# A selective scan shared over three engines: state inputs and output products moved from VectorE to GpSimd and TensorE

### Which function is being tuned?

```python
x = x + attention(layernorm(x))          # 512 tokens, 256 columns, 16 heads
x = x + ffn(layernorm(x))                # ternary weights, 1024 hidden
x = x + mamba(layernorm(x))              # the change lies here
x = x + ffn(layernorm(x))

def mamba(inputs):                       # D_INNER 512 channels, 16 states
    x, res = split(inputs @ W_in)
    x = silu(depthwise_conv_same(x, K_conv) + b_conv)
    A = -exp(A_log)
    delta, B, C = split(inputs @ W_x)    # 64, 16 and 16 columns
    delta = softplus(delta @ W_dt + b_dt)
    # for each channel d and state n, over the tokens t:
    #   h[t] = exp(delta[t,d] * A[d,n]) * h[t-1] + delta[t,d] * x[t,d] * B[t,n]
    #   y[t,d] = sum over n of h[t] * C[t,n]
    y = (scan(...) + x * D) * silu(res)
    return y @ W_out + b_out
```

### What was edited?

Even and odd steps are now done in different ways.

- Even steps: GpSimd makes the inputs (from SBUF into SBUF) and, after the scan, the product with C. ScalarE writes the decays into one fixed pair of PSUM banks, so the decays of step i + 2 wait for the scan of step i. VectorE only scans, 128 x 1024 in one instruction.
- Odd steps: TensorE makes the inputs in PSUM. It multiplies a turned copy of delta x (tokens on partitions) by a diagonal matrix of B's values, four 128x128 matmuls for each channel tile, into one fixed pair of banks, so those of step i + 2 wait for the product of step i. VectorE scans in two halves, in place in PSUM, and multiplies by C in two halves.
- The diagonal matrices (four of 128x128 for each odd state) are made by ScalarE between the decays of the first pair, the first by VectorE; TensorE turns delta x, ScalarE copies it out.
- The sums of states, and the term with D, go through 64x64 quarters of the array: two matmuls for each tile, each with 64 rows and 64 columns. For odd tiles the two halves of the channels are swapped on the way, and the columns of the gate's weights and the rows of W_out are loaded to match.
- Only the even rows of B are spread by DMA. Convolution, step sizes, gates and output projection of the first pair are placed at other steps, and banks are assigned anew.

`POOL_CH` is empty, so branches on it do nothing.

```diff
...
-        decays = [decay[:, r, :, :] for r in range(RING)] + [
+        decays = [decay[:, r, :, :] for r in range(RING)]
+        states = [hst[:, r, :, :] for r in range(RING)]
+        held = xt16[:, :, :, :].rearrange("p a c n -> p (a c n)").bitcast(FP32).rearrange("p (e t) -> p e t", e=PD)
+        times_c = [chs[:, r, :, :] for r in range(RING)] + [
             kt[:, 4:8, :].rearrange("p h n -> p (h n)").bitcast(FP32).rearrange("p (e t) -> p e t", e=PD)]
-        states = [hst[:, r, :, :] for r in range(RING)] + [
-            xt16[:, :, :, :].rearrange("p a c n -> p (a c n)").bitcast(FP32).rearrange("p (e t) -> p e t", e=PD)]
-        DEEP = RING + 1
...
+        turned = [x[:, :, :] for x in (xa, xn)]
         LAST = PAIRS * NS - 1
...
-        early = chs[:, :, :, :].rearrange("p s e t -> p (s e) t")
+        early = times_c[RING - 1]
...
-        XDBL_BANK, X_BANK, Z_BANK, RES_BANK = 2, (3, 6, 7, 4), (5, 2, 3, 6), (5, 2, 7, 4)
-        CONV_BANK = (7, 4)
-        Y_BANK = (0, 1, 3, 6)
+        PE_SLOT, POOL_SLOT = 0, 2
+        XDBL_BANK, B_BANK, X_BANK, Z_BANK, RES_BANK = 2, 3, (6, 7, 6, 7), (4, 5, 6, 7), (6, 7, 6, 7)
+        CONV_BANK = (6, 7)
+        TURN_BANK = (4, 6)
+        Y_BANK = (4, 5, 6, 7)
...
+        def decay_in(i):
+            return decays[i // 2 % RING] if on_pe(i) else ps[:, POOL_SLOT:POOL_SLOT + PD, :]
+        def inputs_in(i):
+            return ps[:, PE_SLOT:PE_SLOT + PD, :] if on_pe(i) else states[i // 2 % RING]
...
         def du_times_b(i):
             q, n = divmod(i, NS)
-            return states[i % DEEP], du[:, q * PD:(q + 1) * PD, :], bbc[:, n, :].unsqueeze(1).to_broadcast([P, PD, SEQ])
+            return inputs_in(i), du[:, q * PD:(q + 1) * PD, :], bbc[:, n // 2, :].unsqueeze(1).to_broadcast([P, PD, SEQ])
+        def state_times_c(i):
+            return times_c[i % TC_RING], state_of(i), cbc[:, i % NS, :].unsqueeze(1).to_broadcast([P, PD, SEQ])
...
+            spread_rows(bbc, slice(0, 1), b_even, "bload0")
+            spread_rows(bbc, slice(1, 3), b_even, "bload1")
+            spread_rows(cbc, slice(0, 4), c_rows, "cload0")
+            spread_rows(bbc, slice(3, NB), b_even, "bload2")
+            for i in range(1, 4):
+                spread_rows(cbc, slice(4 * i, 4 * i + 4), c_rows, f"cload{i}")
...
+            def inputs(i):
+                n = i % NS
+                pool.wait_ge(s["du"], PD * (i // NS + 1))
+                pool.wait_ge(s[f"bload{b_group(n)}"], LD)
+                if i >= 2 * RING:
+                    pool.wait_ge(s["ch_p"], pool_products(i - 2 * RING))
+                g.tensor_tensor(*du_times_b(i), ALU.mult).then_inc(s["dbu_g"], 1)
+            def product(i):
+                pool.wait_ge(s[f"cload{i % NS // 4}"], LD)
+                if i >= TC_RING:
+                    pool.wait_ge(s["yacc"], i - TC_RING + 1)
+                pool.wait_ge(s["scan"], scans(i))
+                g.tensor_tensor(*state_times_c(i), ALU.mult).then_inc(s["ch_p"], 1)
+            inputs(2)
+            inputs(4)
+            for i in range(0, LAST, 2):
+                product(i)
+                if i + 2 * RING <= LAST:
+                    inputs(i + 2 * RING)
+                if i + 1 in POOL_CH:
+                    product(i + 1)
...
-                if i >= DEEP:
-                    act.wait_ge(s["scan"], i - DEEP + 1)
+                if i == 0:
+                    act.wait_ge(s["zeroed"], 1)
+                if on_pe(i) and i >= 2 * RING:
+                    act.wait_ge(s["scan"], scans(i - 2 * RING))
+                elif not on_pe(i) and i >= 2:
+                    act.wait_ge(s["scan"], scans(i - 2))
...
-                    ins = a.activation(decays[i % DEEP][:, e, 1:SEQ], delta[:, d, 1:SEQ], ACT.Exp, scale=aneg[:, d, n:n + 1])
...
+            def du_turned(q):
+                for b in range(2):
+                    act.wait_ge(s["turn"], 2 * q + b + 1)
+                    a.activation(turned[q][:, 2 * b:2 * b + 2, :],
+                                 ps[:, TURN_BANK[q] + b, :].rearrange("p (a n) -> p a n", a=2), ACT.Copy).then_inc(s["turned"], 1)
+            def diagonals(k):
+                act.wait_ge(s["b_out"], 1)
+                for tt in range(TT):
+                    ins = a.activation(diag[:, k, tt, :], ident, ACT.Copy, scale=bt[:, tt, k:k + 1])
+                ins.then_inc(s["diag"], 1)
...
             for i in range(PAIRS * NS):
                 decay_of(i)
+                if i == 0:
+                    du_turned(0)
+                if i < NS - 1 and i % 2 == 1:
+                    diagonals(i // 2 + 1)
...
-                    gate(0)
-                    gate(1)
                     a.preload_act_table_set(EXP_LN)
-                if i == GATES_AT:
-                    gate(2)
-                    gate(3)
+                if i == TURNED_AT:
+                    du_turned(1)
+                if i in GATES_AT:
+                    for d in range(GATES_AT.index(i) * PD, (GATES_AT.index(i) + 1) * PD):
+                        gate(d)
                     a.preload_act_table_set(EXP_LN)
...
+            dve.wait_ge(s["b_rows"], 1)
+            v.tensor_copy(bt[:, :, :], ps[:, B_BANK, 0:TT * NB].rearrange("p (a n) -> p a n", a=TT)).then_inc(s["b_out"], 1)
+            v.tensor_tensor(diag[:, 0, :, :], ident.unsqueeze(1).to_broadcast([P, TT, P]),
+                            ps[:, B_BANK, 0:TT * NB].rearrange("p (a n) -> p a n", a=TT)[:, :, 0:1].to_broadcast([P, TT, P]),
+                            ALU.mult).then_inc(s["diag"], 1)
+            dve.wait_ge(s["xdev"], 1)
+            dve.wait_ge(s["b_out"], 1)
+            dve.wait_ge(s["diag"], 1)
+            v.memset(ps[:, POOL_SLOT:POOL_SLOT + PD, 0:1], 0.0).then_inc(s["zeroed"], 1)
...
             def scan(i):
-                if i == 0:
-                    dve.wait_ge(s["dbu0"], 1)
-                else:
-                    dve.wait_ge(s["decay"], i + 1)
-                    dve.wait_ge(s["dbu"], i)
-                if i == 0:
-                    for e in range(PD):
-                        dve.wait_ge(s[("decay_first", "decay")[e]], 1)
-                        ins = v.tensor_tensor_scan(states[0][:, e, :], decays[0][:, e, :], states[0][:, e, :], 0.0,
-                                                   ALU.mult, ALU.add)
-                    ins.then_inc(s["scan"], 1)
-                elif i < BY_TILE:
-                    flat = states[i % DEEP].rearrange("p d t -> p (d t)")
-                    v.tensor_tensor_scan(flat, decays[i % DEEP].rearrange("p d t -> p (d t)"), flat, 0.0,
+                dve.wait_ge(s["decay"], i + 1)
+                flat = inputs_in(i).rearrange("p d t -> p (d t)")
+                dve.wait_ge(s["dbu_g"], i // 2)
+                v.tensor_tensor_scan(flat, decay_in(i).rearrange("p d t -> p (d t)"), flat, 0.0,
+                                     ALU.mult, ALU.add).then_inc(s["scan"], 1)
...
+            def scan_by_tile(i):
+                dve.wait_ge(s["decay"], i + 1)
...
+                for e in range(PD):
+                    dve.wait_ge(s["dbu_p"], PD * (i // 2) + e + 1)
+                    v.tensor_tensor_scan(state_of(i)[:, e, :], decay_in(i)[:, e, :], inputs_in(i)[:, e, :], 0.0,
                                          ALU.mult, ALU.add).then_inc(s["scan"], 1)
...
+            def product(i):
+                dve.wait_ge(s[f"cload{i % NS // 4}"], LD)
+                if i >= TC_RING:
+                    dve.wait_ge(s["yacc"], i - TC_RING + 1)
+                for e in range(PD):
+                    dve.wait_ge(s["scan"], scans(i, e))
+                    v.tensor_tensor(times_c[i % TC_RING][:, e, :], state_of(i)[:, e, :], cbc[:, i % NS, :],
+                                    ALU.mult).then_inc(s["ch_v"], 1)
...
-            scan(0)
...
-            inputs(1)
-            times_c(0)
-            for i in range(1, BY_TILE):
-                scan(i)
-                inputs(i + 1)
-                if i > 1:
-                    times_c(i - 1)
...
+            for i in range(1, LAST + 1):
+                if on_pe(i):
+                    scan_by_tile(i)
+                    if i not in POOL_CH:
+                        product(i)
+                else:
+                    scan(i)
                 if i == STEP_AT:
                     step(1)
                 if i == STEP_TIMES_U_AT:
-                    for d in range(PD, DT - 1):
+                    for d in range(PD, DT):
                         step_times_u(d)
-                if i == NS + 2:
+                if i == GATED_AT:
                     gated(0)
...
+            def turn(q):
+                pe.wait_ge(s["du"], PD * (q + 1))
+                for b in range(2):
+                    for tt in (2 * b, 2 * b + 1):
+                        for e in range(PD):
+                            o = (tt % 2) * PD * P + e * P
+                            ins = tp(ps[:, TURN_BANK[q] + b, o:o + P], du[:, q * PD + e, tt * P:(tt + 1) * P], ident)
```

(149 more changed lines are left out.)

67 lines of the change are left out of this document (29 added, 38 removed).

### What did one profiled run look like?

The page is one execution under the profiler, slowest core; times in us unless marked ns, Lnnn a source line. Parts: engine busy times, 40 slices in busy tenths (PEclk is TensorE's granted clock), DMA queues, the critical chain, the costliest instruction groups (busy, mean ns, idle before and its releaser), DMA issues.

```text
span 287.9 us, 2513 instructions; the slowest of 8 cores (280.9 to 287.9 us)
## 1 busy us (share of the span) xinstructions
PE 230.9 (80%) x876; PEld 111.0 (39%) x876; DVE 233.8 (81%) x270; ACT 143.0 (50%) x201; POOL 36.3 (13%) x37
## 2 busy tenths in 40 slices
PE   7595899999999999654866748569578865979994
PEld 7351242214878733221323213214224321328763
DVE  4139778697745579999999999999999999986442
ACT  3264779995486379953572328231323311002780
POOL 3057449000030300000040000000000000000300
PEclk9689799999999999959795999758857886688888
DMA  6995000000000059993000000000000000000002
GB/s 146 306 348 188 6 0 2 0 3 0 1 2 0 2 146 256 299 321 153 0 0 0 0 2 2 0 0 0 0 0 0 0 0 0 0 0 2 0 1 75
DMA packets 5903, 16.29 MB, mean 57 GB/s; under 512 B 672, under 2 KB 3488, under 8 KB 4864
## 3 DMA queue, kind: packets, MB, share of 16 engines
q1 hardware_dynamic: 5888, 16.09, 18.0%
HBM read 15.50 MB, written 0.59 MB: 56 GB/s over the span
## 4 chain that ended last, share of the span: by engine, by line
DVE 43%; PE 36%; issue 12%; ACT 3%; DMA 3%; DVEq 1%; SPq 0%
DVE arena L826 17%; DVE arena L872 8%; DVE xt L826 6%; PE ps L1150 5%; PE ps L977 5%; PE ps L1126 4%; DMA wqkv<-in_w_qkv 3%; DVE xt L872 3%; PE ps L1004 3%; PE ps L946 3%; PE ps L1032 3%; PE ps L1267 2%; PE ps L935 2%; PE ps L913 2%; PE ps L921 2%
## 5 line engine op out<-in xcount | busy, mean ns | idle before, releaser
L1267 PE MATMUL ps<-arena,cst 128*128 128x512 f32 x128 | 80.7, 765 | 43.1 <-DVE arena L841 41.3
L1267 PEld LDWEIGHTS ps<-arena,cst 128*128 128x128 f32 x128 | 26.6, 227 | 92.0 <-DVE arena L841 63.6
L519 ACT ACTIVATE arena<-h_lo,vec 128x511 f32<-128x511 f32 x48 | 31.7, 713 | 52.3 <-DVE arena L826 52.3
L826 DVE TENSOR_TENSOR_SCAN arena<-arena 128x1024 f32<-128x1024 f32 x22 | 50.1, 2278 | 0.1
L466 ACT ACTIVATE arena<-ps 128x1536 f32<-128x1536 f32 (+1 forms) x22 | 30.3, 1414 | 3.8 <-PE ps L1126 3.2
L872 DVE TENSOR_TENSOR arena<-qk,arena 128x1024 f32<-128x1024 f32 x23 | 28.5, 1237 | 0.0
L841 DVE TENSOR_TENSOR arena<-arena 128x1024 f32<-128x1024 f32 x23 | 27.8, 1211 | 0.0
L606 DVE TENSOR_TENSOR h_lo<-hid,h_hi 128x512 f16<-128x512 f32 x16 | 11.2, 702 | 14.3 <-ACT hid L417 14.3
L519 ACT ACTIVATE qk<-h_lo,vec 128x511 f32<-128x511 f32 x16 | 10.7, 713 | 18.0 <-DVE xt L826 18.0
L312 POOL TENSOR_TENSOR yo<-yo,rows 128x1024 f32<-128x1024 f32 x1 | 2.3, 2348 | 117.3 <-ACT yo L384 117.3
L1150 PE MATMUL ps<-arena 128*32 128x512 f32 x128 | 16.4, 602 | 0.0
(11 more groups left out here) (150 smaller groups left out, 344.6 us busy)
## 6 DMA issues: line engine op xcount, KB each, us to landing
arena<-bc_rows SPq DMA_DIRECT2D x8, 1024.0 KB, 17.8
h_hi<-in_w1t SPq DMA_DIRECT2D x1, 1024.0 KB, 13.1
h_lo<-in_w2t SPq DMA_DIRECT2D x1, 1024.0 KB, 16.5
win<-in_w_in SPq DMA_DIRECT2D x1, 1024.0 KB, 12.1
wqkv<-in_w_qkv SPq DMA_DIRECT2D x1, 768.0 KB, 9.2
xa<-in_x SPq DMA_DIRECT2D x2, 256.0 KB, 3.8
arena<-in_rope SPq DMA_DIRECT2D x1, 512.0 KB, 10.3
parts<-in_parts SPq DMA_DIRECT2D x1, 512.0 KB, 11.4
```

Source lines behind the costliest of these rows:

```text
L519: ins = a.activation(decays[i % DEEP][:, e, 1:SEQ], delta[:, d, 1:SEQ], ACT.Exp, scale=aneg[:, d, n:n + 1])
L826: v.tensor_tensor_scan(flat, decays[i % DEEP].rearrange("p d t -> p (d t)"), flat, 0.0, ALU.mult, ALU.add).then_inc(s["scan"], 1)
L1267: ins = mm(ps[:, Y_BANK[q * PD + e], :], ident, chs[:, i % RING, e, :], start=(n == 0), stop=(n == NS - 1))
```

### How fast was the old version?

| what | value |
|---|---|
| median of 3 runs | 288.55 us (287.98 to 288.9) |
| the profiled execution: span of its slowest core, core 4 | 287.9 us |
| spans of the 8 cores | 280.9 to 287.9 us |
| VectorE busy | 233.8 us (81%) |
| TensorE busy | 230.9 us (80%) |
| ScalarE busy | 143.0 us (50%) |
| GpSimd busy | 36.3 us (13%) |

### What was predicted before the run?

VectorE was taken to bound the scan stage; 288.5 us less 44 for the stage, plus 9 for waits and 3 ahead of the scan, gave 256.5 us. Predicted 257 us, between 247 and 271.

### Faster or slower?

Faster: a run takes 13.1% less time than it did.

| what | before | after |
|---|---|---|
| median of 4 runs | 288.26 us | 251.57 us |
| ratio of the times, without the longest after | 1 | 0.8691, 95% interval 0.8641 to 0.8741 |
| slowest core of the profiled execution | 287.9 us | 250.4 us |
| scan stage of that core, first scan to last product | 146.0 us | 109.3 us |
| from the last product to the end | 29.9 us | 26.8 us |

The account below looks back on a forecast made before the run.

Parts of the forecast that it names:

- VectorE's work in two steps: Scan stage: one whole scan, two half scans and two half products on VectorE, 6.1 us for two steps, 98 us for 16 times.
- a half product at 0.75 us: Odd steps on VectorE: a half product from PSUM priced like the 0.77 us instructions that read PSUM.
- VectorE's waits and other work: Scan stage: 9 us of waits; 4 us for step sizes, their products and gating.
- lumps of ScalarE's and TensorE's work between the steps: Scan stage: convolution, gates, diagonals and table loads make VectorE wait at single buffers; 9 us, estimated from 1 to 4 us lumps.
- GpSimd at full rate: Scan loop: beside VectorE instructions with a PSUM operand, GpSimd's two operations take 2.35 us each, 4.7 us in two steps.
- the slow case in the prediction: Scan loop: GpSimd 2.5 times slower, 11.8 us for two steps, stage about 189 us, kernel about 335 us; slower given 0.05.
- start 3 us later: Ahead of the scan: turning B and the first diagonal adds about 3 us.
- stage 44 us less without waits: Scan stage: falls from 146 to 102 us if VectorE never waited.

### Why was the prediction right, and where its terms were off?

**The main cause.** VectorE set the pace of the scan stage before, at 8.9 us for two steps, 9.1 with its other work. The change leaves it 5.61 us for two steps, and the loop's own work in two steps is less than that on every other engine: 4.7 us on GpSimd, 4.1 on TensorE, 2.6 on ScalarE. With VectorE's waits and other work two steps take 6.8 us in the mean. So the stage fell from 146.0 to 109.3 us on the slowest core, 36.7 us, which is nearly the whole change of the kernel (288.26 to 251.57 us in the median). That VectorE's own work is the price is shown by giving part of it back: with the even steps' products again on VectorE two steps took 6.98 us, the stage 119.3 us and the kernel 261.3 us. Of the 22 us of work given back 10 became time, since about 10 us of waits vanished; so VectorE alone sets the pace in the last 40 us of the stage, where it never waits, and before that it shares it with TensorE, ScalarE and a DMA.

**VectorE's work in two steps: forecast 6.1, measured 5.61 us.** The direction and the mechanism were right, the term was too large by 8 us over sixteen pairs. There were two errors of about the same size. The prediction priced a half product at 0.75 us, after other instructions that read PSUM; two of them are listed with 1.27 us, 0.64 each, as much as two half products in the kernel before, whose operands were all in SBUF (1.26 us). That is 0.23 of the 0.5 us. And it added durations, but instructions on VectorE overlap by about 0.1 us: a scan listed with 2.28 us is followed 2.20 us after its start, and the two half products by the next scan after 1.19 us. That is the rest. The distance between starts is the number to add up.

**VectorE's waits and other work: forecast 9 and 4, measured 12.0 and about 7.5 us.** The prediction took the waits for lumps of ScalarE's and TensorE's work between the steps, against single buffers. Two such waits of 2.1 us each are ScalarE's, and most of the rest, 6.9 us, is for inputs from TensorE. It missed a load. The row of B for state 6 lies in the DMA queue behind 1 MB of C and lands 22.7 us after its issue, and through GpSimd's and TensorE's order of work it delays the convolution. With that row loaded earlier the kernel took 246.2 to 246.9 us, against 250.6 and 252.2 beside it. The other work grew by 2.8 us because step sizes and their products are wholly in SBUF and ran into GpSimd: 2.48 and 2.88 us instead of 1.22 and 1.3. What is left of the 7.5 us, 0.9, is mostly the overlap of 0.1 us that is lost at each wait.

**GpSimd at full rate.** The prediction read from two instructions of GpSimd, 1.27 us for 512 columns beside VectorE with a PSUM operand and 3.19 us beside VectorE wholly in SBUF, that GpSimd is not slowed in the first case, and forecast 2.35 us an operation. It was 2.42 and 2.37 us in the mean. That the PSUM operand is the reason is shown by one buffer: with the even decays in SBUF and nothing else changed, the even scans took 3.3 us in the mean instead of 2.28 and the kernel 261.0 us instead of 250.6. But the slow case in the prediction, GpSimd at 2.5 times its duration and a kernel of 335 us, was explained wrongly. The two engines do not slow each other to a lower rate: one waits until the other's instruction is done. In the kernel before this can be read from three instructions.

```profile
147.89 2.29 DVE L826 TENSOR_TENSOR_SCAN arena<-arena 128x1024 f32<-128x1024 f32 x1
148.05 3.19 POOL L366 TENSOR_TENSOR qk<-h_lo,h_hi 128x512 f32<-128x512 f32 x1 [39.47 <-DVE h_lo L795]
...
150.09 2.23 DVE L872 TENSOR_TENSOR arena<-qk,arena 128x1024 f32<-128x1024 f32 x1
```

GpSimd's operation starts just after a scan, and 3.19 us are the 2.1 us until the scan's end and about 1.1 us of its own (1.27 undisturbed); the multiply behind it starts at 150.09, waits until 151.24, and then takes its usual 1.1 us. Who comes first goes through. The Trainium skill, page SBUF — State Buffer, section "SBUF: two separate sides", says the same: the port pair that both use is "an exclusive lock, not a bandwidth split", taken for the whole instruction, and a VectorE instruction with two SBUF inputs needs it. By that rule, the trace agrees, in both orders. Where only the even scan is exposed, this cost 1.6 us in two steps. If all of VectorE's instructions were exposed, the engines would take turns, 5.6 + 4.7 = 10.3 us in two steps, an estimate from the durations above and not tried; the forecast's 11.8 us was near that, but for another reason, and it would have put the loss on GpSimd.

**TensorE.** The prediction gave it only the lumps between the steps. It has more: two steps cost it 2.0 us for inputs and 2.1 us for sums, and the stage keeps it busy for 92.6 of 109.3 us. It fits because the sums run in quarters of the array. With the sums through the whole identity again a step's sum took 1.8 us instead of 1.0, TensorE was busy for 60.7 of 62 us in the second half of the stage, and the kernel took 260.0 us: the stage was 3 to 5 us longer, and 3.5 us of sums were still owed at its end.

**The part behind the stage.** Forecast unchanged, it took 26.8 instead of 29.9 us on the slowest core. Its code is the same; the granted clock there was 1.00 and before 0.81. A core of before with 1.00 took 26.6 us for it, and only two of the eight cores took 29.8 us or more. So these 3.1 us belong to two cores of that execution and not to the change. Why the clock was lower on them is not settled.

**The sum.** Forecast: start 3 us later, stage 44 us less without waits and 9 us of waits, together 32 us less, 257 us. Measured on the slowest core: start 2.3 us later, stage 36.7 us less, tail 3.1 us less. The pair came out 8 us below the forecast, the tail 3 us and the start 0.7 us; waits and other work came out 6.5 us above it. That the sum was within 6 us is in part luck: the two terms inside the stage were off by 8 and 6.5 us and nearly cancelled.

### What carries over to other kernels?

Where VectorE bounds a loop, as here, work could go to GpSimd without slowing VectorE as long as every VectorE instruction of the loop had one operand in PSUM; price an exception by how long it overlaps, and expect the engine that comes second to wait for the whole instruction. Before giving TensorE more, see whether its present work leaves part of the array unused: sums through an identity fit in 64x64 blocks at nearly half the time. And an engine that takes over work in program order carries its waits with it, so look at the first use of each load: one row behind 1 MB in a queue cost 4 to 5 us here.

### What did the runs show of the hardware that I had not expected?

- GpSimd's instruction can hold up VectorE's. A scan of 2.28 us took 3.88 us when it started 0.6 us after GpSimd's 2.35 us operation, and the first two half scans of that kernel took 6.48 us together instead of 2.34.
- A short idle of TensorE was followed by a lower clock in front of the convolution: after waits of 4.3, 2.5 and 0 us the granted clock of the next stretch was 0.60, 0.85 and 1.00, and the same 7 us block of matmuls took 9.28, 7.66 and 7.12 us. The length of the idle alone does not tell: elsewhere the same 16 small matmuls took 2.02 us behind an idle of 2.45 us, 2.47 us behind one of 2.00 and 3.50 us behind one of 3.32.
